# When a decoder layer scatters its routed rows: two groups of scatters moved up one slot, and three steps of the closing in another order

## The chip, the cores and the metric

The kernel runs on one core of a Trainium2 chip. The metric is the device time of one launch in microseconds, smaller is better. The engines are TensorE (PE in the profile), VectorE (DVE), ScalarE (ACT), GpSimd (POOL) and SyncE (SP), each with an instruction queue that it works through in order.

## The reference

One decoder layer over 4 batches of 512 tokens with 128 features, all in float32. Three blocks stand behind one another, each with a residual sum and a layer norm:

```
x = layernorm(x + self_attention(x))            # 16 heads, 4 key heads, rope, causal
x = layernorm(x + cross_attention(x, ctx))      # 16 heads, 77 keys, masked
x = layernorm(x + moe(x) + shared_expert(x))    # 8 experts, the best 2 of each token

logits = x @ gate_w                             # per token
top_v, top_i = top_k(logits, 2);  p = softmax(top_v)
moe(x) = sum over the 2 of p * (silu(x @ Wg[e]) * (x @ Wu[e])) @ Wd[e]
```

Each token has two experts, so there are 4 x 512 x 2 = 4096 pairs of a token and an expert.

## The kernel before, in words

**Units, slots, iterations.** Attention is worked in units: one batch and four heads that share a key head. There are 16 units of self-attention and then 16 of cross-attention, four to a batch. A slot (`slot`, a function of its own on each engine) takes one unit in: PE computes its scores, DVE their row maxima; in the next slots the unit gets its maxima transposed, its shifted scores and exponentials, and its products with the values. Four slots make an iteration. Iterations 0 to 3 take in self-attention, 4 to 7 cross-attention, and in iteration 8 the last units are only finished (on PE, ACT and DVE two slots, then the closing, which is written out by hand; on POOL four slots, of which only the first has an instruction, and then the closing).

**Tails.** When the four units of a batch are done, its tail n (1 to 4 self-attention, 5 to 8 cross-attention; a cross tail belongs to cross batch n - 4, here called batch 1 to 4) follows in the next iteration, spread over the slots: projection (`project`, L674) and residual sum on DVE (`residual`, L1241), statistics (`mean_var`, L1251), on POOL `inverse_std` (L1631 `var_eps`, L1633 `rstd`), on DVE `normalize` (L1259, writes `x_new`), on PE the transposes of `x_new` (`x_transpose`, L687), on ACT their copy `xnT` (L979).

**Routing of a batch.** After a cross tail PE computes the router's logits (`route_logits`, L693), DVE chooses the two best (`choose`), PE counts the pairs ahead of each (`rank_pairs`, L700 and L702), DVE works out the target rows (`place`, L1311 to L1323), puts the pair's number and weight into each row (`name_rows`, L1293; `weigh`, L1299 to L1305, whose last instruction is L1305 `early<-p_top,gap_e`), and ACT copies the rows for the second expert (`second_rows`, L1005). For batches 1 and 2 all this ends in the last slot (k = 3) of the iteration that also holds the tail; batch 3 is routed in the closing, between the last slots' work, and batch 4 at its end.

**Scatters.** When rows, weights and places of a batch are known (`rows_known`, three waits), POOL issues eight indirect DMAs (`scatter_rows`, L1663), one for each 128 pairs, which write the rows into `x_sorted` in DRAM, ordered by expert. The source buffer alternates between two halves; a batch writes its half when the scatter of two batches ago has landed. In the kernel before, batches 1 and 2 are scattered in the first slot (k = 0) of the iteration after their routing, behind `inverse_std` of the next tail (L1701 to L1703). Batches 3 and 4 are scattered after the last slot: two scatters of batch 3, `inverse_std` of tail 8, the other six, and then batch 4:

```
if k == 0 and last_tail.exists:
    inverse_std(last_tail.n)
if k == 0 and ... and last_tail.n - B > 1:
    rows_known(last_tail.n - B - 1)
    scatter_rows(last_tail.n - B - 1, range(QT * TOPK))
```

**What orders the work.** Every engine's order is written out by hand; engines wait for one another by semaphores. POOL waits for the last `mean_var` ahead of `inverse_std`; DVE's `normalize` waits for `rstd`, and the row maxima of the slot stand behind it in DVE's queue; PE's `x_transpose` stands in the second slot of the iteration after a cross tail (k = 1), behind the third chunk of scores and shifted scores, and waits for `x_new`.

**The closing.** On PE the values of the last unit (four heads, L636), the logits of batch 3, the transposes of the output, the shared expert's hidden layer (`shared_hidden`, L779) and down projection (`shared_down`, L789), the last projection (L678), the ranks. On DVE `choose(3)` in three steps with `norm` of the last unit (L1224 `recip`, L1232 `attn`) between the first and the second, `place`, `name_rows`, `weigh`, the shared product (`shared_hid`, L1450), the residual sum of tail 8. When all rows are scattered, SP loads the sorted rows tile by tile, the experts work through 39 tiles, and a last stage sums both pairs of each token and normalizes.

Of the kernel before, what the change touches and what calls it, by code (L numbers as in the profile page):

```python
# [18 lines left out]
B, S, D = 4, 512, 128  # L19
# [3 lines left out]
E, TOPK = 8, 2  # L23
I, IS = 352, 176
QT = S // P
# [120 lines left out]
def wait(eng, semaphore, value):  # L146

    if not isinstance(value, int) or value > 0:
        eng.wait_ge(semaphore, value)
# [40 lines left out]
def decoder(nc, xT, x, ctxT, ctx, mask, wq, wq_rot, wk, wk_rot, wv, wo, w_out, gate_w,  # L190
            w_gate, w_up, w_down, q_cos, q_sin, k_cos, k_sin, out):
    ctx_stack = ExitStack()
    with ctx_stack:
# [343 lines left out]
        def _(pe):  # L537
# [88 lines left out]
            def values(u, n):  # L626

                if n == 0:
                    pe.wait_ge(vu_ready, u.count(1, 1))
                    if not u.second:  # L630
                        wait(pe, o_out, u.pairs())
                    if isinstance(u.it, int):
                        wait(pe, v_ready, 1)
                if u.cross:
                    pe.wait_ge(p_ready, u.chunks(n + 1))
                    last = nc.tensor.matmul(ov[n * VW:(n + 1) * VW, :], v_unit[:, u.k, n, :],  # L636
                                            probs[:, u.off % 2, n * S:(n + 1) * S], start=not u.second, stop=bool(u.second),
                                            skip_group_check=True)
                else:
                    pe.wait_ge(p_masked, u.count(QT, n + 1))  # L640
                    w = S - n * P
                    for g in range(G):
                        a = SELF_J_COL[n] + g * w
                        last = nc.tensor.matmul(ov[g * VW:(g + 1) * VW, n * P:S], v_unit[:, u.k, n, :],  # L644
                                                probs[:, u.off % 2, a:a + w], start=(n == 0 and not u.second),
                                                stop=bool(n == QT - 1 and u.second),
                                                skip_group_check=True)
                if n == G - 1:
                    last.then_inc(pv_done, 1)
# [24 lines left out]
            def project(n, cross):  # L674
                pe.wait_ge(aT_out, n)
                to = oT if isinstance(n, int) and n == 2 * B else tb
                for i in range(QT):
                    last = nc.tensor.matmul(to[:, i * D:(i + 1) * D], attnT[:, i * P:(i + 1) * P],  # L678
                                            proj_sb[cross][:, :], start=True, stop=True)
                last.then_inc(y_ready, 1)  # L680
# [9 lines left out]
            def route_logits(n):  # L690
                pe.wait_ge(xnT_s, n - B)
                for i in range(QT):
                    last = nc.tensor.matmul(tb[:, i * E:(i + 1) * E], xnT[:, i * P:(i + 1) * P], gate_sb[:, :],  # L693
                                            start=True, stop=True)
                last.then_inc(lg_ready, 1)

            def rank_pairs(n):

                pe.wait_ge(chosen_s, 2 * (n - B))
                nc.tensor.matmul(tb[:, 0:QT * E], earlier[:, :], member[:, :], start=True, stop=False, skip_group_check=True)  # L700
                for m in range(1, QT + 1):
                    last = nc.tensor.matmul(tb[:, m * E:(QT + 1) * E], ones_bf[:, :], member[:, 0:(QT + 1 - m) * E],  # L702
                                            start=False, stop=(m == QT), skip_group_check=True)
                last.then_inc(ranked, 1)
# [64 lines left out]
            def shared_hidden(b, c):  # L769
                if (b, c) == (0, 0):  # L770
                    pe.wait_ge(down_loaded, 16 * (SHARED_N + HID_N))
                    pe.wait_ge(wlo_s, 4)
                    pe.wait_ge(s_used, UNITS * (SELF_N + CROSS_N))
                    pe.wait_ge(p_ready, UNITS * (SELF_N + CROSS_N))
                pe.wait_ge(x2_split, b + 2)
                wait(pe, h_ready, b * SHARED_N + c - 1)
                for w, bank in ((0, gb[c]), (1, ub[c])):
                    for n, (wt, xt) in enumerate(passes):
                        last = nc.tensor.matmul(bank[0:SHARED_W, :], wt[:, w, c * SHARED_W:(c + 1) * SHARED_W],  # L779
                                                xt[:, b, :], start=(n == 0), stop=(n == 2))  # L780
                last.then_inc(gu_ready, 1)
# [18 lines left out]
            slot(2 * B, 1)  # L800
            for g in range(G):
                values(Unit(2 * B, -1), g)
            route_logits(2 * B - 1)
            out_transpose(Unit(2 * B, -1))
            shared_hidden(0, 0)
            attn_transpose(2 * B, True)
            rank_pairs(2 * B - 1)
            shared_hidden(0, 1)
            project(2 * B, True)
            for c in range(SHARED_N):  # L810
                shared_down(0, c)
                shared_hidden(1, c)
# [341 lines left out]
        def _(dve):  # L1154
# [141 lines left out]
            def weigh(n):  # L1296

                dve.wait_ge(gape_s, n)
                nc.vector.tensor_scalar(gap_1[:, :], gap_e[:, :], 1.0, None, ALU.add).then_inc(rt, 1)  # L1299
                dve.wait_ge(rt, n * 5 - 1)  # L1300
                nc.vector.reciprocal(p_top[:, 0, :], gap_1[:, :]).then_inc(rt, 1)
                dve.wait_ge(rt, n * 5)
                weights = x_rows[:, rows_of(n), :, :, 2 * D + 2:ROW].bitcast(F32)
                nc.vector.tensor_copy(weights[:, :, 0, :], p_top[:, 0, :].unsqueeze(2))
                nc.vector.tensor_tensor(weights[:, :, 1, :], p_top[:, 0, :].unsqueeze(2), gap_e[:, :].unsqueeze(2),  # L1305
                                        ALU.mult).then_inc(weighed, 1)
# [140 lines left out]
            def shared_hid(b, c):  # L1447
                dve.wait_ge(silu_s, b * SHARED_N + c + 1)
                wait(dve, h_free, b * SHARED_N + c - 1)
                nc.vector.tensor_tensor(hid[0:SHARED_W, c, :], silu[0:SHARED_W, c, :], st[c][0:SHARED_W, :], ALU.mult  # L1450
                                        ).then_inc(h_ready, 1)
# [15 lines left out]
            place(n, n - 1)  # L1467
            name_rows(n, n - 1)
            weigh(n)
            shared_hid(0, 0)  # L1470
            for step in range(3):
                residual(2 * B, B - 1, step)
            shared_hid(0, 1)
            split_x(n)
# [71 lines left out]
        def _(pool):  # L1546
# [88 lines left out]
            def last_part(n):  # L1635

                pool.wait_ge(xmid, n)
                pool.tensor_tensor(xparts[:, 2, :], xrest[:, :], xparts[:, 1, :], ALU.subtract).then_inc(xlo, 1)
# [14 lines left out]
            def rows_known(n):  # L1653

                wait_apart(pool, rows_ready, n, passed)
                wait_apart(pool, weighed, n, passed)
                wait_apart(pool, pair_s, n * PAIR_STEPS, passed)

            def scatter_rows(n, pairs):

                for m in pairs:
                    i, r = m // TOPK, m % TOPK
                    pool.indirect_dma_start(x_sorted[:, :], bass.IndirectOffsetOnAxis(  # L1663
                        ap=pair_row[:, rows_of(n), m:m + 1], axis=0), x_rows[:, rows_of(n), i, r, :].bitcast(I32),
                        None).then_inc(x_scattered[rows_of(n)], 16)
# [25 lines left out]
            def slot(it, k, kind=None, before=None):  # L1691
                new, now = Unit(it, k, kind), Unit(it, k - 2, kind)
                tail, last_tail = Tail(it, kind), Tail(it, before, 1)
                if new.exists:
                    unit_values(new, it)
                later_q = isinstance(it, int) and it == 0 and 1 <= k < B
                if later_q:
                    without_first(k + 1)
                if k == 0 and last_tail.exists:
                    inverse_std(last_tail.n)  # L1700
                if k == 0 and last_tail.exists and last_tail.cross and last_tail.n - B > 1:  # L1701
                    rows_known(last_tail.n - B - 1)
                    scatter_rows(last_tail.n - B - 1, range(QT * TOPK))  # L1703
                for j in range(QT):
                    if now.exists and not now.cross:
                        mask_tile(now, j)
                    between_masks(it * BODY + k, j)
                if k == (3 if last_tail.spread else 1) and last_tail.exists and not last_tail.cross:
                    last_part(last_tail.n)
                if later_q:  # L1710
                    third(k + 1)
                if isinstance(it, int) and it == 0 and k < B - 1:
                    rotate(k + 2)
# [86 lines left out]
```

## Time and profile before

| what | us |
|---|---|
| median of three timed runs | 446.19 |
| the three runs | 446.1, 446.19, 449.98 |
| the profiled execution | 445.27 |
| its span in the profile | 443.5 |
| PE busy | 381.3 (86%) |
| DVE busy | 281.0 (63%) |
| ACT busy | 245.4 (55%) |
| POOL busy | 182.1 (41%) |

The profile is of one execution. Its span runs from the first to the last instruction and is 1.77 us shorter than that execution's own time. Busy shares are means over stages that differ; a stage is read from its own stretch of the timeline. Cross-attention ends at about 293 us, the closing at about 322 us, and the expert tiles run from there to about 414 us.

### The profile page before, as it was taken

The numbers are of one execution on the slowest core, as the hardware profiler recorded it, in microseconds if no ns is written. First come the engines' busy times: TensorE is split into PE (matmuls) and PEld (weight loads), VectorE is DVE, ScalarE is ACT, GpSimd is POOL, SyncE is SP. The second block draws the span as 40 slices with busy tenths as digits, with TensorE's granted clock in tenths as the row PEclk, the third lists the DMA queues.
The fourth block names the chain that finished last, engine by engine and source line by source line (L and its number), as shares of the span: only waits on it lengthen the run. The fifth ranks groups of instructions, "written<-read, shape, count | busy, mean of one in ns | idle before, by whom it ended". The sixth has DMA issues, their size and how long they took to land.

```text
span 443.5 us, 9727 instructions
## 1 busy us (share of the span) xinstructions
PE 381.3 (86%) x2955; PEld 214.3 (48%) x2956; DVE 281.0 (63%) x783; ACT 245.4 (55%) x497; POOL 182.1 (41%) x308
## 2 busy tenths in 40 slices
PE   8988999997999899988999797899869999999500
PEld 3534344443344444442445444456537877778400
DVE  6388688879887878761576777667913343444172
ACT  1103477666566566565677767574405655656324
POOL 3634443655463423243011107177702444444443
PEclk9899999998899999996999999899988999999955
DMA  6572036331122212014562213011112222221162
GB/s 208 194 200 70 29 91 196 105 105 41 50 92 60 66 50 85 27 55 107 150 145 89 75 37 95 6 44 42 50 48 56 62 60 60 65 60 36 37 213 72
DMA packets 30751, 36.94 MB, mean 83 GB/s; under 512 B 4701, under 2 KB 24301, under 8 KB 30589
## 3 DMA queue, kind: packets, MB, share of 16 engines
q1 hardware_dynamic: 20856, 24.17, 18.5%
q10 hardware_dynamic: 7589, 7.65, 6.0%
q0 software_dynamic: 2272, 4.69, 3.2%
q8 instruction: 19, 0.31, 0.3%
q14 instruction: 15, 0.12, 0.1%
HBM read 24.55 MB, written 11.77 MB: 82 GB/s over the span
## 4 chain that ended last, share of the span: by engine, by line
PE 57%; DVE 14%; POOL 7%; issue 7%; DMA 7%; ACT 5%; SPq 1%; ACTq 0%; POOLq 0%; DVEq 0%
PE ov L644 7%; DVE neg_max L1391 7%; PE sc L586 7%; PE mT L858 6%; PE st L622 5%; PE sc L843 5%; PE st L843 4%; POOL x_sorted L1663 3%; PE ov L636 3%; ACT probs L963 3%; DMA Q<-q_rows 2%; PE sc L589 2%; PE st L615 2%; PE mT L541 2%; PE tb L678 2%
## 5 line engine op out<-in xcount | busy, mean ns | idle before, releaser
L1391 DVE TENSOR_REDUCE neg_max<-sc 128x1 f32<-128x384 f32 (+4 forms) x240 | 136.9, 595 | 60.5 <-PE sc L589 29.9
L963 ACT ACTIVATE probs<-st 128x512 f32<-128x512 f32 (+1 forms) x176 | 94.0, 559 | 60.4 <-PE st L622 57.8
L1626 POOL TENSOR_SCALAR_AFFINE_SELECT probs<-probs 128x512 f32<-128x512 f32 x64 | 41.3, 646 | 79.2 <-ACT probs L963 78.4
L586 PE MATMUL sc<-K,Q 72*128 72x128 bf16 (+3 forms) x256 | 65.8, 308 | 8.3 <-DVE neg_max L1391 7.1
L622 PE MATMUL st<-Q,K 75*128 75x512 bf16 (+3 forms) x256 | 65.3, 308 | 3.9 <-ACT probs L963 2.9
L1728 POOL DMA_INDIRECT y_pairs<-probs,t_at x39 | 37.4, 960 | 59.3 <-ACT probs L1125 58.7
L958 ACT ACTIVATE probs<-st 77x512 f32<-77x512 f32 x64 | 37.4, 594 | 27.0 <-PE st L617 26.7
L644 PE MATMUL ov<-probs,v_unit 128*32 128x128 f32 (+3 forms) x512 | 47.6, 464 | 1.0 <-POOL probs L1626 1.0
L586 PEld LDWEIGHTS sc<-K,Q 72*128 72x128 bf16 x256 | 20.7, 97 | 52.7 <-DVE neg_max L1391 43.6
L589 PE MATMUL sc<-causal,ident_bf 128*128 128x128 bf16 (+2 forms) x176 | 43.6, 248 | 0.0
L1500 DVE COPY t_at<-early 128x2 uint32<-128x2 uint32 x39 | 7.0, 179 | 55.3 <-PE tb L835 55.3
L1115 ACT ACTIVATE probs<-sc 128x352 f32<-128x352 f32 x39 | 18.1, 464 | 38.0 <-PE st L843 38.0
L1663 POOL DMA_INDIRECT x_sorted<-early,pair_row x32 | 31.6, 986 | 10.5 <-issue 8.5
L622 PEld LDWEIGHTS st<-Q,K 75*128 75x128 bf16 x256 | 22.3, 100 | 24.5 <-ACT probs L963 11.6
L858 PE MATMUL mT<-wd_sb,probs 128*128 x234 | 32.9, 277 | 0.8 <-ACT probs L1125 0.7
L858 PEld LDWEIGHTS mT<-wd_sb,probs 128*128 128x128 f32 x234 | 29.5, 194 | 1.3 <-issue 1.3
L843 PE MATMUL sc<-w_hi,early 128*128 x78 | 25.2, 323 | 5.0 <-DVE probs L1506 3.2
L580 PEld LDWEIGHTS sc<-early,Q 128*128 128x128 bf16 x256 | 15.1, 100 | 21.0 <-issue 7.9
L843 PE MATMUL st<-w_hi,early 128*128 x78 | 25.1, 322 | 0.0
L615 PE MATMUL st<-Q,early 128*128 128x512 bf16 x64 | 24.8, 387 | 0.0
L1506 DVE TENSOR_TENSOR probs<-probs,st 128x352 f32<-128x352 f32 x39 | 20.3, 521 | 2.5 <-ACT probs L1115 1.5
L580 PE MATMUL sc<-early,Q 128*128 128x77 bf16 x256 | 20.0, 202 | 1.3 <-DMA Q<-q_rows 1.2
(247 smaller groups left out, 690.7 us busy)
## 6 DMA issues: line engine op xcount, KB each, us to landing
Q<-q_rows SPq DMA_DIRECT2D x32, 288.0 KB
early<-x_sorted SPq DMA_DIRECT2D x39, 65.0 KB, 1.8
probs<-y_pairs SPq DMA_DIRECT2D x8, 256.0 KB, 5.1
q_rows<-xparts SPq DMA_DIRECT2D x12, 128.0 KB, 2.8
early<-in_w_gate ACTq DMA_DIRECT2D x2, 748.0 KB, 5.6
early<-in_w_up ACTq DMA_DIRECT2D x2, 748.0 KB, 4.7
k_rows<-parts SPq DMA_DIRECT2D x3, 384.0 KB, 2.9
K<-k_rows SPq DMA_DIRECT2D x16, 72.0 KB
```

The source lines that it names most:

```text
L586: nc.tensor.matmul(bank[:, n * w:(n + 1) * w], Q[0:ROWS, u.k, g, i * P:(i + 1) * P], K[0:ROWS, u.k, 0:w], start=(n == 0), stop=False, skip ...
L589: last = nc.tensor.matmul(diag, ident_bf[:, :], causal[:, 0:len(heads), :], start=False, stop=True, skip_group_check=True)
L622: last = nc.tensor.matmul(bank[:, n * w:(n + 1) * w], K[0:ALL_ROWS, u.k, j * P:(j + 1) * P], Q[0:ALL_ROWS, u.k, g, j * P:S], start=True, s ...
L644: last = nc.tensor.matmul(ov[g * VW:(g + 1) * VW, n * P:S], v_unit[:, u.k, n, :], probs[:, u.off % 2, a:a + w], start=(n == 0 and not u.se ...
L843: last = nc.tensor.matmul(bank[:, 0:I], t_xT[:, x.half, m * P:(m + 1) * P], wt[:, w, bass.ds(e * I + IS, I)], start=(m == 0 and wt is w_hi ...
L858: last = nc.tensor.matmul(yb[:, 0:D], t_hT[x.half][:, j * P:(j + 1) * P], wd_sb[:, bass.ds(e * HID_N + j, 1), :].rearrange("p a d -> p (a ...
L958: nc.scalar.activation(probs[0:SK, u.off % 2, c * S:(c + 1) * S], bank[0:SK, :], ACT.Exp, scale=float(D) ** -0.5).then_inc(p_ready, 1)
L963: nc.scalar.activation(probs[:, u.off % 2, a:a + w], bank[:, 0:w], ACT.Exp, scale=float(HD) ** -0.5).then_inc(p_ready, 1)
L1391: nc.vector.tensor_reduce(to, of, AX_X, ALU.max, negate=True).then_inc(s_used, 1)
L1626: pool.affine_select(out=diag, in_=diag, compare_op=ALU.is_ge, fill=0.0, base=0, pattern=[[0, G], [1, P]], channel_multiplier=-1).then_inc ...
L1663: pool.indirect_dma_start(x_sorted[:, :], bass.IndirectOffsetOnAxis(ap=pair_row[:, rows_of(n), m:m + 1], axis=0), x_rows[:, rows_of(n), i, ...
L1728: pool.indirect_dma_start(y_pairs[:, :], bass.IndirectOffsetOnAxis(ap=t_at[:, x.n, 0:1], axis=0), t_y[:, x.n, :], None).then_inc(y_stored[ ...
```

## The change

Three edits. On POOL the scatters of batches 1 and 2 move from the first slot of the next iteration to the last slot (k = 3) of the iteration in which the batch is routed and its rows are named. On PE, in the closing, the logits of batch 3 come after the first two heads of values in place of after all four, and the last projection comes ahead of the second shared hidden chunk. On DVE the residual sum of tail 8 comes ahead of the first shared product.

```diff
             for g in range(G):
                 values(Unit(2 * B, -1), g)
-            route_logits(2 * B - 1)
+                if g == 1:
+                    route_logits(2 * B - 1)
             out_transpose(Unit(2 * B, -1))
             shared_hidden(0, 0)
             attn_transpose(2 * B, True)
             rank_pairs(2 * B - 1)
+            project(2 * B, True)
             shared_hidden(0, 1)
-            project(2 * B, True)
...
             weigh(n)
+            residual(2 * B, B - 1, 0)
             shared_hid(0, 0)
-            for step in range(3):
+            for step in (1, 2):
                 residual(2 * B, B - 1, step)
...
                 if k == 0 and last_tail.exists:
                     inverse_std(last_tail.n)
-                if k == 0 and last_tail.exists and last_tail.cross and last_tail.n - B > 1:
-                    rows_known(last_tail.n - B - 1)
-                    scatter_rows(last_tail.n - B - 1, range(QT * TOPK))
...
+                if k == 3 and last_tail.exists and last_tail.cross and last_tail.n - B < B - 1:
+                    rows_known(last_tail.n - B)
+                    scatter_rows(last_tail.n - B, range(QT * TOPK))
```

POOL's queue from the last slots of iteration 6 to the closing, before (`var_eps` and `rstd` are `inverse_std`, `x_sorted` the scatters, `v_unit` the copy of a unit's values; a number behind x counts equal rows):

```order
L1613 COPY v_unit<-ctx_sb 128x4x8 x4
L1631 TENSOR_SCALAR var_eps<-mean_var 128x4
L1633 TENSOR_TENSOR rstd<-var_eps,minus_half 128x4
L1663 DMA x_sorted<-early,pair_row 18304x130 x8
L1613 COPY v_unit<-ctx_sb 128x4x8 x3
L1631 TENSOR_SCALAR var_eps<-mean_var 128x4
L1633 TENSOR_TENSOR rstd<-var_eps,minus_half 128x4
L1663 DMA x_sorted<-early,pair_row 18304x130 x10
```

and after the change:

```order
L1615 COPY v_unit<-ctx_sb 128x4x8 x3
L1665 DMA x_sorted<-early,pair_row 18304x130 x8
L1615 COPY v_unit<-ctx_sb 128x4x8
L1633 TENSOR_SCALAR var_eps<-mean_var 128x4
L1635 TENSOR_TENSOR rstd<-var_eps,minus_half 128x4
L1615 COPY v_unit<-ctx_sb 128x4x8 x3
L1665 DMA x_sorted<-early,pair_row 18304x130 x8
L1633 TENSOR_SCALAR var_eps<-mean_var 128x4
L1635 TENSOR_TENSOR rstd<-var_eps,minus_half 128x4
L1665 DMA x_sorted<-early,pair_row 18304x130 x2
```

Each group of eight now stands ahead of the next tail's two instructions, the first of them also ahead of one copy of values; the two that are left behind the second pair are the first of batch 3.

PE's queue in the closing, the difference between both kernels (`tb<-gate_sb,xnT` are the logits, `ov<-probs,v_unit` the values; - is before, + after):

```order
-L636 MATMUL ov<-probs,v_unit 32x512 x4
+L636 MATMUL ov<-probs,v_unit 32x512 x2
 L693 MATMUL tb<-gate_sb,xnT 128x8 x4
+L636 MATMUL ov<-probs,v_unit 32x512 x2
 L655 MATMUL oT<-ident,o_sb 128x128 x4
```

Two heads of values moved behind the logits, and so nearer to the transposes of the output that wait for them.

## Rows read from the trace of the kernel before

**Rows 1.** The page: its head.

```profile
span 443.5 us, 9727 instructions
```

**Rows 2.** Chain of waits, 255 to 326 us: start us, us, what.

```profile
267.04 0.61 DVE x_new L1259 x2
...
268.04 0.52 DVE x_new L1259 x2
...
268.61 0.66 PE tb L687 x4
...
290.85 0.44 PE tb L687 x4
...
291.72 1.73 PE ov L636 x8
293.45 1.00 PE tb L693 x8
...
295.07 0.27 DVE recip L1224
...
299.15 0.08 DVE early L1305
...
321.72 2.29 DMA x_sorted<-early,pair_row
```

**Rows 3.** Timeline of POOL, 238 to 326 us: start us, us, instruction, [idle before].

```profile
265.54 0.27 POOL L1631 TENSOR_SCALAR var_eps<-mean_var 128x4 f32<-128x4 f32 x1 [8.14 <-DVE mean_var L1251]
265.90 1.04 POOL L1633 TENSOR_TENSOR rstd<-var_eps,minus_half 128x4 f32<-128x4 f32 x1
267.14 1.24 POOL L1663 DMA_INDIRECT x_sorted<-early,pair_row  x1 [0.20 <-issue]
...
276.28 0.96 POOL L1663 DMA_INDIRECT x_sorted<-early,pair_row  x1 [0.30 <-issue]
...
289.07 1.12 POOL L1663 DMA_INDIRECT x_sorted<-early,pair_row  x1 [0.20 <-issue]
...
298.08 0.96 POOL L1663 DMA_INDIRECT x_sorted<-early,pair_row  x1 [0.30 <-issue]
299.99 0.96 POOL L1663 DMA_INDIRECT x_sorted<-early,pair_row  x1 [0.95 <-DVE early L1305]
...
302.25 0.84 POOL L1631 TENSOR_SCALAR var_eps<-mean_var 128x4 f32<-128x4 f32 x1
```

**Rows 4.** Timeline of DVE, 238 to 300 us.

```profile
239.91 0.68 DVE L1241 TENSOR_TENSOR z<-tb,x_all 128x512 f32<-128x512 f32 x1
...
259.71 0.16 DVE L1305 TENSOR_TENSOR early<-p_top,gap_e 128x4 f32<-128x4 f32 x1
...
262.06 0.68 DVE L1241 TENSOR_TENSOR z<-tb,x_all 128x512 f32<-128x512 f32 x1
...
283.74 0.16 DVE L1305 TENSOR_TENSOR early<-p_top,gap_e 128x4 f32<-128x4 f32 x1
...
287.04 0.38 DVE L1251 BATCH_NORM_AGGREGATE mean_var<-stats 128x2 f32<-128x6 f32 x4
...
289.16 1.12 DVE L1259 TENSOR_SCALAR x_new<-z,mean_var,rstd 128x128 f32<-128x128 f32 x4
```

**Rows 5.** Timeline of PE, 277 to 300 us.

```profile
277.32 0.19 PE L700 MATMUL tb<-member,earlier 128*128 128x32 bf16 x1 [1.85 <-DVE member L1286]
...
298.60 1.05 PE L678 MATMUL oT<-wout_sb,attnT 128*128 128x128 f32 x8
```

**Rows 6.** Timeline of ACT, 277 to 300 us.

```profile
292.25 0.57 ACT L979 COPY xnT<-tb 128x512 f32<-128x512 f32 x1
```

**Rows 7.** Windows: us, busy of each engine, PEclk, DMA share, GB/s.

```profile
278.00:280.00 2.00, 2.00 (x13) 0.45 (x12) 1.60 (x6) 1.05 (x2) 0.00 (x0) 0.57 0.00 0
280.00:282.00 2.00, 2.00 (x16) 1.27 (x13) 1.08 (x2) 0.43 (x1) 0.00 (x0) 0.58 0.00 0
330.00:332.00 2.00, 1.69 (x6) 0.97 (x7) 0.40 (x1) 0.00 (x0) 0.00 (x0) 0.50 0.25 62
```
## The prediction

> **What bounds the kernel now.** I read the page first, for the span, then the chain of waits from 255 us on, then the timelines of POOL, DVE and of all engines around the closing, and last the windows, for TensorE's clock. The span is 443.5 us [rows 1]; the profiled execution took 445.27 us, so 1.77 us lie outside the span, and the median of the three timed runs is 446.19 us, 0.92 us more. I add the change to both alike.
>
> The chain [rows 2] is to be read as a list of what had no slack. In it stands, for cross batch 2 (tail 6, iteration 7), the row of the normalization, DVE x_new at 267.04, and behind it the transposes of x_new on PE at 268.61. So the layer norm of a cross batch is on the path in the slots that follow it. The same pattern stands once more for batch 3 (tail 7): x_new at 289.16 [rows 4], its transposes at 290.85, the values, the logits at 293.45, `recip` at 295.07, the weights at 299.15, and at the end of the stretch the last scatter's DMA at 321.72 [rows 2]. Nothing in this list is far from its neighbour: what is late by a microsecond at one row is late at all that follow.
>
> What makes x_new possible is `rstd`, two small instructions of POOL (`var_eps` and a power), which wait for `mean_var`. On POOL's timeline [rows 3] they end at 265.90 + 1.04 = 266.94, and DVE starts x_new 0.1 us later, at 267.04: POOL is waited for there. For batch 3 x_new starts at 289.16, when DVE has ended what stood before it. In both places the eight scatters of the batch before come right behind `rstd`: 267.14 to 276.28 + 0.96 = 277.24 (10.1 us), and 289.07 to 298.08 + 0.96 = 299.04 (10.0 us). The eight are issued 1.26 to 1.30 us apart, one after the other, and POOL can do nothing else meanwhile. They cost the path nothing now: the first batch's lie over slots in which POOL has little to do, and the second's end at 299.04, just ahead of the weights of batch 3, which end at 299.15 + 0.08 = 299.23 and which the next scatters (299.99) have to wait for anyway.
>
> **The scatters, part by part.** The number of scatters stays 32; the edit moves 16 of them on POOL's in-order queue. Those of batch 1 go from behind `rstd` of batch 2 to ahead of a copy into `v_unit` and of that `rstd`; those of batch 2 likewise go ahead of `rstd` of batch 3. Each group waits for the weights of its own batch, then holds POOL for 10 us. POOL's other duty in the slot, `rstd`, is queued behind it, DVE's x_new waits for that, DVE's row maxima stand behind x_new in DVE's queue, and PE's transposes wait for x_new.
>
> First group: the weights of batch 1 end at 259.71 + 0.16 = 259.87 [rows 4]. From the end of the weights to the first scatter it takes 299.99 - 299.23 = 0.76 us [rows 2, 3]. So the scatters start at 260.64 and end 10.0 us later, at 270.64. Behind them come one copy of values into `v_unit` (an estimate of 0.2 us) and `var_eps` with `rstd`: 1.40 us where they ran unhindered (265.54 to 266.94), 2.0 us where they came straight behind a scatter (`var_eps` at 302.25 has 0.84 us in place of 0.27 [rows 3]; with the power's 1.04 and 0.1 between). I take 1.4, as that copy stands between; `rstd` ends at 272.25 in place of 266.94. **5.3 us** late (5.3 to 5.9). PE's transposes started at 268.61 as soon as x_new had ended, at 268.04 + 0.52 = 268.56 [rows 2], and the work behind is held by engines in order, so all of it is passed on.
>
> Second group, in the times of before, without the first delay (it shifts all alike): the weights of batch 2 end at 283.90 [rows 4], the scatters run from 284.67 to 294.67, and `mean_var` of batch 3 has been there since 287.04 + 0.38 = 287.42 [rows 4]. No copy stands between here, so I take 2.0 us: `rstd` ends at 296.67, x_new starts at 296.75 in place of 289.16, 7.6 us late. The transposes started at 290.85, when x_new had ended at 290.28, so 0.55 us of this was slack: **7.05 us** (6.4 to 7.1).
>
> What is gained in the closing is nothing: POOL is free of the second group earlier, but it ended 0.2 us ahead of the wait for the next weights as it was. The later scatters, 10 and then 8 with `rstd` between, stay as they are, 1.27 us apart.
>
> **The clock.** Both stalls leave PE without work: from about 268 us for 5.3 us and from 290.7 for some 6.5. After PE's wait of 1.85 us for `member`, which ended at 277.32 [rows 5], the two stretches from 278 to 282 show a mean granted clock of 0.57 and 0.58 [rows 7], between the levels of 1.2 and 2.4 GHz; at the head of the tile stage 330 to 332 shows 0.50, the lower level. What such a stretch costs can be read in two ways. By the windows, 4 us at 0.575 lose 4 x 0.425 = 1.7 us. By DVE's rows, from the residual sum to the weights it was 259.71 - 239.91 = 19.80 us in iteration 6, without such a stretch, and 283.74 - 262.06 = 21.68 us in iteration 7, with it: 1.9 us more [rows 4]. The work just after each stall is mostly PE's (transposes, values and logits stand in the chain there). I take 1.7 us for each stall, **3.4 us** in all; the bounds are 0, should the later low stretch only move forward, and 3.0 each, if it takes in 6 us at the 0.50 of the tile stage.
>
> **The edits in the closing.** Logits between values: xnT is ready at 292.25 + 0.57 = 292.82 [rows 6], the logits started at 293.45, behind all four heads of values. With heads 2 and 3 behind them they can start at about 292.87, 0.58 us earlier. But the 1.73 us of values for four heads [rows 2] then end a logits' length later: two heads (0.87 us) behind 292.87 + 1.00 give 294.74 in place of 293.45. ACT's copy of the output, PE's transposes of it and DVE's `recip` follow; on DVE `recip` and the product stand between the first step of the choice and the others. A copy like that of xnT (0.57), four transposes like those at 290.85 (0.44) and three hand-overs of 0.05 put `recip` at 295.90 to 295.95, where it was at 295.07 [rows 2]. So everything behind it, the choice of batch 3 included, is **0.85 us** later (bounds: 0.6 earlier, if the choice counted alone, and 1.3 later).
>
> The last projection behind the ranks starts 1.2 us earlier than 298.60 [rows 5], but its reader, the residual sum, stands on DVE behind the weights, which end at 299.23; it moves ahead by one instruction, to 299.23, and the shared product that it changed places with comes in between it and the statistics. The statistics come after both as before: 0 us (0.1 either way). PE's shared down-projection gets its input 0.6 us later, which the wait for the last x_new covers, as `rstd` of the last tail still stands behind two scatters on POOL; if that cover is gone it costs up to 0.6.
>
> **A rule weighed.** The first scatter beside DVE's x_new took 1.24 us (267.14) and 1.12 us (289.07), against 0.96 for those after it [rows 3]: a stretch of 0.28 us at most. The Trainium skill, SBUF — State Buffer, under "SBUF: two separate sides", has it that descriptors for a DMA from GpSimd's queue cannot be written while VectorE holds the port pair that the two share, and gives ~620 ns against ~3100 ns beside a VectorE copy. By that figure eight scatters in a slot full of DVE work would take 25 us, an estimate from that page; the rows here agree with the direction alone.
>
> **Sum.** 5.3 + 7.05 + 0.85 + 3.4 = 16.6 us. Against the profiled execution 445.27 + 16.6 = 461.9 us; against the median 446.19 + 16.6 = 462.8 us, which is my forecast: slower by 3.7%. A difference under about 1% (4.5 us) would not be told from no change here.
>
> **Rivals.** (a) The same two stalls, but without a lower clock after them: 446.19 + 13.2 = 459.4 us. For it speaks that a low stretch follows at 278 as it is, which a new one could replace; against it, that both stalls are longer than the wait ahead of that stretch. 18%. (b) Only one stall is passed on, as the pipeline of slots makes good the first before the closing, where all waits are counted anew: 7.05 + 0.85 + 1.7 give 455.8 us. Against it: PE and DVE stand in the chain without a break. 8%. (c) Not slower: POOL is what ends the closing. The chain has scatters from 299.99 to 321.72, so a POOL that comes 10 us earlier to batch 3, with logits 0.6 and a projection 1.2 us earlier, would give 446.19 - 1.8 = 444.4 us. It decides from the point where `rstd` is ready before x_new is wanted, that is where eight scatters hold POOL for under 5.6 us (259.87 to 265.54, when `var_eps` starts now) in place of 10. Against it stand the 1.26 us between scatters, every time; 6%. (d) Scatters beside DVE's work all stretch as the first did: 16 x 0.28 = 4.5 us more, 467.3 us. 6%. What the Trainium skill's page SBUF — State Buffer states, as told above, points that way, and further. The forecast itself has 62%.
>
> **How the numbers follow.** The forecast with its own bounds reaches from 459.4 (no lower clock) to 466.5 (3.0 us for each low stretch, the slower `rstd`). With (b) partly and (d) partly taken in I give 456.5 to 467. Faster by over 1%: 3%, within 1%: 3% (both from c), slower: 94%.
>
> **What would show it.** In the profile after: eight scatters from about 260.6, `rstd` of batch 2 ending near 272.3, x_new waiting for POOL by 5 us and then by 7; PE idle ahead of both transposes of x_new; slices of PEclk under 9 behind them; logits ahead of two heads of values and `recip` of the closing about 5 us behind the transposes, where it was 4.2. From the first batch-3 scatter to the end the profile should be what it was. The forecast is wrong if `rstd` is issued on time, if POOL waits for `mean_var` as now (8.14 us ahead of 265.54 [rows 3]), or if the first scatters of batch 3 start before about 312 us.

## The result: slower by 17.2 us, where 16.6 were forecast

The median of four runs is 463.64 us (461.5 to 466.34), against 446.45 us before; the ratio is 1.037 with a 95% interval of 1.0294 to 1.0445. The forecast was 462.8 us. Executions of one kernel differ by several microseconds here, and the profiles of three of the experiments (a0, e1, e5) were taken in executions over 1.5% above the fastest of their kernel, so the kernels are compared below by stretches of the trace, of which spans are no part.

The head of the page after the change:

```profile
span 464.6 us, 9696 instructions
...
PE 382.9 (82%) x2924; PEld 215.9 (46%) x2956; DVE 281.4 (61%) x783; ACT 245.8 (53%) x497; POOL 182.0 (39%) x308
```

PE's busy time is nearly what it was, the span 21.1 us longer. 4.7 us of that lie ahead of the edits: the residual sum of tail 5 starts at 244.62 where it started at 239.91 [rows 4], and no instruction before it has moved. From there to the start of the last scatter it was 321.72 - 239.91 = 81.81 us [rows 2, 4]; now it is 342.18 - 244.62 = 97.56 us, **15.75 us more**. What follows the start of the last scatter is 464.6 - 342.18 = 122.42 us against 443.5 - 321.72 = 121.78, 0.64 us longer.

POOL's timeline (start us, us, instruction, idle before it) shows the first link of the chain:

```profile
265.56 1.24 POOL L1665 DMA_INDIRECT x_sorted<-early,pair_row  x1 [10.28 <-DVE early L1306]
...
274.68 0.96 POOL L1665 DMA_INDIRECT x_sorted<-early,pair_row  x1 [0.30 <-issue]
275.64 0.22 POOL L1615 COPY v_unit<-ctx_sb 128x32 f32<-128x32 f32 x1
275.83 0.25 POOL L1633 TENSOR_SCALAR var_eps<-mean_var 128x4 f32<-128x4 f32 x1
276.16 1.05 POOL L1635 TENSOR_TENSOR rstd<-var_eps,minus_half 128x4 f32<-128x4 f32 x1
...
295.64 1.12 POOL L1665 DMA_INDIRECT x_sorted<-early,pair_row  x1 [10.12 <-DVE early L1306]
...
304.64 0.96 POOL L1665 DMA_INDIRECT x_sorted<-early,pair_row  x1 [0.30 <-issue]
305.64 0.24 POOL L1633 TENSOR_SCALAR var_eps<-mean_var 128x4 f32<-128x4 f32 x1
305.96 1.04 POOL L1635 TENSOR_TENSOR rstd<-var_eps,minus_half 128x4 f32<-128x4 f32 x1
320.41 1.10 POOL L1665 DMA_INDIRECT x_sorted<-early,pair_row  x1 [13.40 <-DVE early L1306]
...
342.18 0.96 POOL L1665 DMA_INDIRECT x_sorted<-early,pair_row  x1 [0.30 <-issue]
```

Eight scatters run from 265.56 to 275.64, straight behind the weights, then the copy into `v_unit`, then `var_eps` and `rstd`, which end at 277.21; the second group from 295.64 to 305.60, with `rstd` ending at 307.00. POOL no longer waits for `mean_var` ahead of either `var_eps`, where the row of before had 8.14 us [rows 3]. Behind the second group there is an idle stretch of 13.40 us ahead of batch 3's first scatter: POOL was early there, and nothing came of it.

DVE's timeline has the next link, the waits of x_new, and the stations of each tail (z is the residual sum, L1306 the last step of the weights):

```profile
244.62 0.68 DVE L1242 TENSOR_TENSOR z<-tb,x_all 128x512 f32<-128x512 f32 x1
...
264.44 0.16 DVE L1306 TENSOR_TENSOR early<-p_top,gap_e 128x4 f32<-128x4 f32 x1
...
266.79 0.68 DVE L1242 TENSOR_TENSOR z<-tb,x_all 128x512 f32<-128x512 f32 x1
...
277.32 0.60 DVE L1260 TENSOR_SCALAR x_new<-z,mean_var,rstd 128x128 f32<-128x128 f32 x2 [5.76 <-POOL rstd L1635]
...
286.68 0.18 DVE L1269 COPY logits<-tb 128x32 f32<-128x32 f32 x1
...
294.70 0.16 DVE L1306 TENSOR_TENSOR early<-p_top,gap_e 128x4 f32<-128x4 f32 x1
296.51 0.69 DVE L1242 TENSOR_TENSOR z<-tb,x_all 128x512 f32<-128x512 f32 x1 [1.65 <-PE tb L678]
...
307.12 1.11 DVE L1260 TENSOR_SCALAR x_new<-z,mean_var,rstd 128x128 f32<-128x128 f32 x4 [6.77 <-POOL rstd L1635]
...
313.04 0.19 DVE L1269 COPY logits<-tb 128x32 f32<-128x32 f32 x1 [0.45 <-PE tb L693]
...
315.37 0.36 DVE L1225 RECIPROCAL recip<-oT 128x32 f32<-128x32 f32 x1 [1.73 <-PE oT L655]
```

x_new waits 5.76 us and then 6.77 us for POOL; [rows 2, 4] have these instructions at 267.04 and 289.16. PE's waits in the stretch from 255 to 345 us (us in total, times, longest) carry it on:

```profile
PE tb L687 <- DVE x_new L1260: 12.5, 2, 6.3
PE tb L700 <- DVE member L1287: 4.0, 4, 1.6
```

The two transposes themselves, on PE's timeline:

```profile
278.88 1.12 PE L687 MATMUL tb<-ident,x_new 128*128 128x128 f32 x4 [6.21 <-DVE x_new L1260]
...
308.28 1.11 PE L687 MATMUL tb<-ident,x_new 128*128 128x128 f32 x4 [6.33 <-DVE x_new L1260]
```

They wait 6.21 and 6.33 us for x_new. The first of them comes 278.88 - 266.79 = 12.09 us behind its residual sum, where it was 268.61 - 262.06 = 6.55 [rows 2, 4]; the second 308.28 - 296.51 = 11.77 us, where in the timelines of the kernel before (DVE, then PE) it was 290.69 - 285.41 = 5.28:

```profile
285.41 0.69 DVE L1241 TENSOR_TENSOR z<-tb,x_all 128x512 f32<-128x512 f32 x1 [1.51 <-PE tb L678]
290.69 0.60 PE L687 MATMUL tb<-ident,x_new 128*128 128x128 f32 x4
```

So the stalls are 5.54 and 6.49 us. They then cost clock (windows: us, busy of each engine, PEclk, DMA share, GB/s):

```profile
278.00:280.00 2.00, 1.12 (x8) 1.06 (x9) 1.21 (x4) 0.00 (x0) 0.00 (x0) 0.50 0.00 0
282.00:284.00 2.00, 2.00 (x15) 0.98 (x17) 0.48 (x1) 1.94 (x5) 0.00 (x0) 0.50 0.50 129
306.00:308.00 2.00, 0.00 (x0) 0.00 (x0) 0.89 (x4) 0.00 (x0) 1.01 (x1) 0.50 0.10 33
310.00:312.00 2.00, 2.00 (x6) 0.24 (x5) 0.10 (x1) 1.58 (x3) 0.00 (x0) 0.55 0.00 0
312.00:314.00 2.00, 1.99 (x14) 1.06 (x12) 1.16 (x6) 0.00 (x0) 0.00 (x0) 1.00 0.00 0
```

0.50 is the lower level of 1.2 GHz. PE had done nothing from 272.7 to 278.9 us and from 302.0 to 308.3 us, and both times it takes up its work at this level; it is at 1.00 again from about 284.5 and from about 312 us on.

All kernels of this study, by starts of the same instructions in their timelines (z5, z6 and z7 are DVE's residual sums of tails 5, 6 and 7; then the first transpose of tail 7's x_new on PE and the last scatter on POOL), in us. From z5 to z6 each has 22.15 to 22.18:

| kernel | z6 to z7 | z7 to transposes | transposes to last scatter | z5 to last scatter |
|---|---|---|---|---|
| before | 23.35 | 5.28 | 31.03 | 81.81 |
| after | 29.72 | 11.77 | 33.90 | 97.56 |
| a0, after again | 29.50 | 11.76 | 33.78 | 97.21 |
| e1, scatters only | 28.94 | 11.76 | 35.22 | 98.09 |
| e3, batch 1 only | 29.27 | 5.28 | 31.14 | 87.87 |
| e11, batch 2 only | 23.23 | 11.87 | 33.10 | 90.37 |
| e4, four ahead | 22.13 | 6.67 | 31.06 | 82.03 |
| e13, six ahead | 25.90 | 9.21 | 34.07 | 91.35 |
| e5, products in stalls | 27.19 | 11.76 | 33.91 | 95.04 |
| e14, the same again | 27.19 | 11.78 | 32.45 | 93.59 |
| e2, closing only | 23.45 | 5.28 | 32.39 | 83.29 |
| e7, logits only | 21.85 | 5.28 | 32.36 | 81.65 |
| e8, projection, residual | 23.44 | 5.28 | 31.06 | 81.94 |
| e12, products at member | 21.83 | 5.28 | 31.00 | 80.28 |

### The profile page after: what moved, and what is told of

It is laid out like the page before. It is cut to its first block, busy times and chain, and to the rows that moved or that the text cites. A ratio compares the mean times of both kernels' runs of the same rounds, so it can differ in the third digit from the quotient of the medians.

```text
span 464.6 us, 9696 instructions
## 1 busy us (share of the span) xinstructions
PE 382.9 (82%) x2924; PEld 215.9 (46%) x2956; DVE 281.4 (61%) x783; ACT 245.8 (53%) x497; POOL 182.0 (39%) x308
## 3 DMA queue, kind: packets, MB, share of 16 engines
q1 hardware_dynamic: 20856, 24.17, 17.2%
HBM read 24.55 MB, written 11.77 MB: 78 GB/s over the span
## 4 chain that ended last, share of the span: by engine, by line
PE 50%; DVE 17%; DMA 9%; POOL 8%; issue 8%; ACT 5%; SPq 1%; ACTq 0%; POOLq 0%; DVEq 0%
PE ov L644 7%; DVE neg_max L1392 7%; PE sc L586 6%; PE mT L859 5%; PE st L622 5%; POOL x_sorted L1665 5%; PE sc L844 4%; PE st L844 4%; DMA Q<-q_rows 3%; ACT probs L964 2%; PE ov L636 2%; PE sc L589 2%; DMA K<-k_rows 2%; PE ov L852 1%; PE oT L852 1%
## 5 line engine op out<-in xcount | busy, mean ns | idle before, releaser
L586 PE MATMUL sc<-K,Q 72*128 72x128 bf16 (+3 forms) x256 | 66.8, 312 | 12.3 <-DVE neg_max L1392 6.6
L589 PE MATMUL sc<-causal,ident_bf 128*128 128x128 bf16 (+2 forms) x163 | 39.4, 242 | 0.0
L615 PE MATMUL st<-Q,early 128*128 128x512 bf16 x52 | 20.7, 399 | 0.1
```

What stands on the lines that cost most here:

```text
L586: nc.tensor.matmul(bank[:, n * w:(n + 1) * w], Q[0:ROWS, u.k, g, i * P:(i + 1) * P], K[0:ROWS, u.k, 0:w], start=(n == 0), stop=False, skip ...
L589: last = nc.tensor.matmul(diag, ident_bf[:, :], causal[:, 0:len(heads), :], start=False, stop=True, skip_group_check=True)
```

## The experiments

**Which edit costs the time.** The changed kernel was run again beside one with the scatters' edit alone, the closing undone:

```diff
-                if g == 1:
-                    route_logits(2 * B - 1)
+            route_logits(2 * B - 1)
...
-            project(2 * B, True)
             shared_hidden(0, 1)
+            project(2 * B, True)
...
-            residual(2 * B, B - 1, 0)
             shared_hid(0, 0)
-            for step in (1, 2):
+            for step in range(3):
```

Expected of the changed kernel: 

> The changed kernel once more, beside the others. Theory (two stalls of 5.5 and 6.5 us behind the scatters, 0.85 us from the logits' new place, 2 to 3 us of lower clock): 460 to 465 us. Its last scatter should start 15.5 to 16 us later than in the kernel before, counted from the residual sum of tail 5, whatever the head of the program took.

Expected of the scatters alone: 

> Only the scatters of batches 1 and 2 move; the closing on PE and DVE stands as before. Theory: nearly all of the loss, 0.85 us less than the changed kernel: 15.5 to 16.4 us above the kernel before. Rival (the closing's edits carry a share of their own, of some 4 us): under 13 us above it.

465.39 and 464.54 us, against 448.13 us for the kernel before on that chip; the ratios of both are 1.0334 (1.0239 to 1.0429 and 1.0258 to 1.0411). The stretch of the changed kernel came again within 0.35 us (15.40 us over the kernel before, 0.1 under what was expected). The scatters carry most of the loss, 15.0 us by the middle of e1's ratio; its interval reaches down to 11.6 us, so the times alone do not shut out the rival, a share of some 4 us for the closing. The traces of the next runs do. That the closing's edits add 0.85 us cannot be seen in these times. (e1's long way from the transposes to the last scatter, 35.22 us, is of a profile in which PE stayed at the lower clock until 320.8 us, 9.4 us behind the transposes; no other one has that, and nothing is read from it.)

**One stall at a time.** In e3 only batch 1's scatters move, in e11 only batch 2's; both have the closing of before.

```diff
 # e3
+                if k == 0 and last_tail.exists and last_tail.cross and last_tail.n - B > 2:
+                    rows_known(last_tail.n - B - 1)
+                    scatter_rows(last_tail.n - B - 1, range(QT * TOPK))
...
-                if k == 3 and last_tail.exists and last_tail.cross and last_tail.n - B < B - 1:
+                if k == 3 and last_tail.exists and last_tail.cross and last_tail.n - B == 1:
 # e11: == 2 in both conditions
```

Expected of batch 1 alone: 

> Only batch 1's scatters move; batch 2's stay behind rstd, the closing as before. Theory: the first stall alone, 5.5 us, and 0.7 us net of lower clock (2.5 us lost behind the stall, 1.85 us of the later low stretch not there any more): 6.2 us above the kernel before, x_new of the next tail waiting 5.5 us for POOL. Rival (pipeline makes the first stall good): under 2 us. Rival (the lower clock comes on top, the later stretch stays): 8 us.

Expected of batch 2 alone: 

> Only batch 2's scatters move ahead of rstd of batch 3; batch 1's stay, the closing as before. Theory: the second stall alone, 6.5 us to the transposes of x_new, and 1.5 to 4 us of lower clock behind it (the later the clock comes back, the more): 8 to 10.5 us above the kernel before, and with batch 1 alone (6.1 us by the traces) the whole of the change. Rival (the two stalls share a cause and the second is shorter without the first): under 5 us.

e3 took 453.38 us (ratio 1.0099, 1.0044 to 1.0154), e11 455.31 us against 446.45 (ratio 1.0259, 1.02 to 1.0319). By the traces e3 is 87.87 - 81.81 = 6.06 us longer, e11 90.37 - 81.81 = 8.56 us, both as the theory had it. Together these are 14.62 of the 15.75 us of the changed kernel, which leaves 1.13 us for the closing's edits and not the rival's 4. In e3 the whole loss lies between z6 and z7, the rest is as before to 0.1 us; in e11 z7 stands where it did, and the loss begins behind it. Nothing made the first stall good, and the second was as long without the first (11.87 us to the transposes, 11.77 with it). e11 has the low stretch behind the second stall, but not the closing's edits: its 33.10 us from the transposes to the last scatter stand against 33.90 with them, 0.8 us for the logits' new place also beside the lower clock.

**How many scatters ahead.** Four, or six, in the slot that names the rows, the others behind `rstd`; the closing of before.

```diff
 # e4; e13 has 6 in place of QT
                 if k == 0 and last_tail.exists:
                     inverse_std(last_tail.n)
+                if k == 0 and last_tail.exists and last_tail.cross and last_tail.n - B > 1:
+                    scatter_rows(last_tail.n - B - 1, range(QT, QT * TOPK))
...
-                    scatter_rows(last_tail.n - B, range(QT * TOPK))
+                    scatter_rows(last_tail.n - B, range(QT))
```

Expected of four: 

> Four scatters of batches 1 and 2 in the slot that names the rows, the other four behind rstd as before; closing as before. Theory (POOL is held 5.0 us in place of 10): rstd of batch 2 0.3 us late, that of batch 3 2.0 us, of which 0.55 is slack: 1.8 us above the kernel before, no lower clock behind the first. Rival (any scatter ahead costs the whole stall, as the rows' landing is waited for): 10 us and more above it.

Expected of six: 

> Six scatters of batches 1 and 2 in the slot that names the rows, two behind rstd; closing as before. Theory (POOL is held 7.5 us, 1.26 us per scatter): rstd of batch 2 2.9 to 3.0 us late against the residual sum (4 ahead gave 0.5, 8 gave 5.5), the transposes of batch 3's x_new 3.9 us late, and some of the lower clock: 7 to 10 us above the kernel before. Rival (the stall is all or nothing): as with eight, 15 us and more.

DVE's x_new with four ahead (z and x_new of tail 6, then of tail 7):

```profile
264.55 0.68 DVE L1241 TENSOR_TENSOR z<-tb,x_all 128x512 f32<-128x512 f32 x1
...
270.01 0.60 DVE L1259 TENSOR_SCALAR x_new<-z,mean_var,rstd 128x128 f32<-128x128 f32 x2 [0.70 <-POOL rstd L1633]
...
286.68 0.69 DVE L1241 TENSOR_TENSOR z<-tb,x_all 128x512 f32<-128x512 f32 x1 [1.65 <-PE tb L678]
...
292.08 1.22 DVE L1259 TENSOR_SCALAR x_new<-z,mean_var,rstd 128x128 f32<-128x128 f32 x4 [1.57 <-POOL rstd L1633]
```

and with six:

```profile
271.12 0.60 DVE L1259 TENSOR_SCALAR x_new<-z,mean_var,rstd 128x128 f32<-128x128 f32 x2 [3.22 <-POOL rstd L1633]
...
296.96 1.22 DVE L1259 TENSOR_SCALAR x_new<-z,mean_var,rstd 128x128 f32<-128x128 f32 x4 [4.10 <-POOL rstd L1633]
```

x_new waits 0.70 and 1.57 us for POOL with four ahead, 3.22 and 4.10 with six, 5.76 and 6.77 with eight. From four to eight that is 1.27 us for each scatter in tail 6 and 1.30 in tail 7, about the distance of 1.26 to 1.27 us at which POOL issues them. The stall is what is left when POOL's hold outlasts the wait for `mean_var`: with four it begins. The time of four ahead was 447.48 us against 447.83 (ratio 1.0015, 0.9974 to 1.0056), no difference, where 1.8 us were expected: 1.4 us are there, from z7 to the transposes, but z6 to z7 is 1.2 us shorter: the low stretch of before at 278 us is not in this profile, which is at 1.00 from 250 to 302 us. Six ahead is 9.5 us longer by the trace, as expected; its runs took 460.11 us (454.29 to 464.6, ratio 1.0388, 1.0308 to 1.0467), more than that, and the profiled one is the shortest of them. What the longer ones had in addition no profile shows.

**The clock.** The changed kernel got work for PE in both stalls (e5, and e14 again); and the kernel before got work in the wait for `member`, which comes ahead of its low stretch.

```diff
 # e5, e14
             def x_transpose(n, cross):
+                if isinstance(n, int) and n in (2 * B - 2, 2 * B - 1):
+                    pe.wait_ge(z_done, n)
+                    for _ in range(24):
+                        nc.tensor.matmul(tb[:, :], ident_bf[:, :], causal[:, :, :].rearrange("p g t -> p (g t)"), start=True, stop=True)
                 pe.wait_ge(ln_done, n)
 # e12, on the kernel before
                     if c == 0 and k == 3 and last_tail.exists and last_tail.cross:
+                        pe.wait_ge(rt, (last_tail.n - B) * 5 - 4)
+                        for _ in range(8):
+                            nc.tensor.matmul(tb[:, :], ident_bf[:, :], causal[:, :, :].rearrange("p g t -> p (g t)"), start=True, stop=True)
                         rank_pairs(last_tail.n)
```

Expected of products in the stalls: 

> The changed kernel with 24 constant products (5.2 us at the full clock) on PE ahead of each of the two transposes of x_new, behind a wait for the residual sum, so that PE works in the stalls. Theory: granted clock 1.00 behind both stalls; the second gains 2 us, the first 0.7 us (2.5 us gained, 1.85 us given back where the later stretch runs low again): 2 to 3 us under the changed kernel. Rival (the clock costs nothing here, other engines end the chain): the same time within 0.5 us.

Expected of the second run of it: 

> The kernel with products in both stalls once more, for a second profile, as its timed runs (453 to 460 us) lay 8 us under the changed kernel's and its profile only 2.3 us from the residual sum of tail 5 to the last scatter. If the gain is made behind the stalls, that stretch is under 93 us in this profile (97.6 in the changed kernel, 95.0 in the first profile of this one); if the runs differ elsewhere (waits for the first rows, low stretches at the head of the tile stage), it is 95 us again and the residual sum of tail 5 comes before 244 us or the last scatter is followed by under 120 us.

Expected of products at `member`: 

> The kernel before with 8 constant products on PE (1.7 us) in the wait for member, in iterations 6 and 7. Theory (the low stretch at 278 to 282 us costs 1.5 to 1.9 us): no low stretch there, and 1.2 to 1.7 us less from the residual sum of tail 6 to that of tail 7. Rival (the clock costs nothing, as other engines end the chain there): no change in that stretch.

The products took 457.33 and 459.4 us (ratios 1.0145, 1.0068 to 1.0223, and 1.0297, 1.023 to 1.0364). Beside the first the changed kernel had 465.39 us (1.0334, 1.0239 to 1.0429), so e5 is faster than it; e14's interval overlaps with that of the changed kernel's 463.64 us (1.0294 to 1.0445), and there the gain is read from the trace alone. In the second profile the windows behind both stalls (275 to 279, 304 to 306) are at full clock:

```profile
275.00:277.00 2.00, 2.00 (x21) 1.32 (x22) 1.43 (x6) 0.85 (x2) 0.00 (x0) 1.00 0.00 0
277.00:279.00 2.00, 2.00 (x19) 0.83 (x17) 0.39 (x2) 2.00 (x5) 0.21 (x1) 1.00 0.50 117
304.00:306.00 2.00, 1.99 (x12) 1.11 (x12) 1.17 (x6) 0.48 (x1) 0.00 (x0) 1.00 0.00 0
```

From z6 to z7 both profiles have 27.19 us, 2.53 less than the changed kernel: the first stall's gain was larger than expected, as the low stretch behind the wait for `member` did not come back. Behind the second stall the first profile gained nothing, as it had a low stretch from 314.4 to 317.7 us instead; the second had none and gained 33.90 - 32.45 = 1.45 us. So it ended at 93.59 us, 3.97 less than the changed kernel, between the two cases of its expectation. The first profile was of an execution 9.5 us longer than the second (465.87 against 456.36): 7.47 us of that lay ahead of z5 (248.10 there, 240.63 here) and 1.45 behind the second stall. The rival, that the clock costs nothing, falls with both. That e5's timed runs lie 8 us under the changed kernel's is more than the 3.97 us that any trace shows, and the rest stays unexplained.

In the kernel before with products at `member` (PE's timeline, then windows) the low stretch of [rows 7] is gone:

```profile
276.52 1.89 PE L731 MATMUL tb<-causal,ident_bf 128*128 128x512 bf16 x8
278.52 0.19 PE L700 MATMUL tb<-member,earlier 128*128 128x32 bf16 x1
```

```profile
278.00:280.00 2.00, 1.90 (x25) 0.72 (x23) 1.86 (x11) 0.57 (x2) 0.93 (x4) 1.00 0.10 33
280.00:282.00 2.00, 2.00 (x24) 1.07 (x17) 2.00 (x5) 1.19 (x5) 0.00 (x0) 1.00 0.00 0
```

z6 to z7 fell from 23.35 to 21.83, by 1.52 us, in the range that was expected. The time is 444.92 against 446.45 us with a ratio of 0.9984 (0.9944 to 1.0025): a gain of 1.5 us in the trace that the timed runs do not resolve.

**The closing alone.** Each on the kernel before: all three edits (e2), the logits (e7), projection and residual (e8).

```diff
 # e7
-            route_logits(2 * B - 1)
+                if g == 1:
+                    route_logits(2 * B - 1)
 # e8
+            project(2 * B, True)
             shared_hidden(0, 1)
-            project(2 * B, True)
...
+            residual(2 * B, B - 1, 0)
             shared_hid(0, 0)
-            for step in range(3):
+            for step in (1, 2):
```

Expected of all three: 

> Only the three steps of the closing change; the scatters stay where they were. Theory (norm and with it the choice of batch 3 come a logits' length later): 0.85 us above the kernel before (0.6 to 1.3). Rival (logits 0.6 and projection 1.2 us earlier count): up to 1.8 us under it.

Expected of the logits: 

> Only the logits of batch 3 stand between the values. Theory: 0.85 us above the kernel before, recip of the closing 0.85 us later against the transposes of x_new, logits 0.6 us earlier. Rival: 0.6 us under it.

Expected of projection and residual: 

> Only the last projection behind the ranks and the residual sum first. Theory: no change within 0.2 us, mean_var of tail 8 where it was against the weights of batch 3. Rival: up to 1.2 us under the kernel before.

448.22, 447.66 and 446.72 us against 447.83: ratios of 1.0004 (0.9954 to 1.0053), 0.9964 (0.9915 to 1.0012) and 0.9988 (0.9949 to 1.0026), none told from no change. The traces tell them apart, from the transposes of tail 7 to the last scatter: 32.39, 32.36 and 31.06 us against 31.03. Kernels whose closing is that of before agree to 0.14 us there (31.00 to 31.14, where PE is at full clock). So the logits cost 1.33 us, just past the upper bound of 1.3, and the other two nothing. The stations of e7, on all engines:

```profile
292.74 1.05 PE L636 MATMUL ov<-probs,v_unit 128*32 128x512 f32 x4
...
293.97 1.06 PE L693 MATMUL tb<-gate_sb,xnT 128*128 128x8 f32 x8 [0.17 <-ACT xnT L980]
...
294.95 1.05 PE L636 MATMUL ov<-probs,v_unit 128*32 128x512 f32 x4
...
296.05 0.59 ACT L970 COPY o_sb<-ov 128x512 f32<-128x512 f32 x1 [1.62 <-PE ov L636]
...
296.69 0.66 PE L655 MATMUL oT<-ident,o_sb 128*128 128x128 f32 x4 [0.69 <-ACT o_sb L970]
...
297.39 0.36 DVE L1225 RECIPROCAL recip<-oT 128x32 f32<-128x32 f32 x1 [1.72 <-PE oT L655]
```

The logits start 2.19 us behind the transposes (291.78), which is 0.5 earlier than before; the two other heads end at 296.00, ACT's copy at 296.64, PE's transposes of it at 297.35, and `recip` starts 5.61 us behind the transposes of x_new, where it was 4.30. DVE waits 1.72 us for it with the rest of the choice queued behind.

## Why the prediction held, and which of its terms missed

The chain that was forecast is the chain that is there: POOL held by eight scatters, `rstd` behind them, DVE's x_new, PE's transposes, each in order. By its terms:

- First stall, 5.3 us: measured 5.54. The scatters began 265.56 - 264.60 = 0.96 us behind the weights, not 0.76.
- Second stall, 7.05 us: measured 6.49. The step that failed is "no copy stands between here, so I take 2.0 us" for `var_eps` and `rstd` straight behind a scatter: they took 307.00 - 305.64 = 1.36 us, `var_eps` 0.24 and not 0.84. The one row from which 0.84 was taken did not stand for the place; in the profile after, `var_eps` of tail 8, at the place of that row, takes 0.47.
- Logits, 0.85 us: the step was mis-sized, 1.33 us with PE at full clock (e7). The 0.87 us for two heads and 0.44 us for the transposes came from the chain, whose pieces begin where the piece before ends; the instructions themselves take 1.05 and 0.66 us in the rows of e7 above, and nothing overlaps them there. Projection and residual, 0 us: measured 0.03. The sign that `recip` would come about 5 us behind the transposes was missed: it comes 5.61 us behind them in e7, and 315.37 - 308.28 = 7.09 us in the changed kernel, where PE is at the lower clock on the way.
- Clock, 3.4 us: each stall did bring a low stretch, taken at 1.7 us. Behind the first it cost 2.53 us (the copy of the logits on DVE starts 286.68 - 278.88 = 7.80 us behind the transposes, where it was 273.88 - 268.61 = 5.27), behind the second 1.45 us (e14); in e11, with the closing of before, the second costs 33.10 - 31.03 = 2.07 us, so logits and low clock do not simply add up. What the sum left out is that 1.5 us of low stretch were already paid in the kernel before, behind the wait for `member`, and are not there after the change: z6 to z7 grew by 6.37 us, 0.83 more than the stall. The net is 0.83 + 1.45, some 2.3 us. The prediction had this as a bound ("should the later low stretch only move forward"), and it happened for one of the two.

The sum of the measured terms, 5.54 + 0.83 + 6.49 + 2.87 (transposes to last scatter, logits and clock together), is 15.73 us, against a forecast of 16.6. Second stall and clock were taken too high, first stall and logits too low, and a part of these misses cancels: that the sum lies within 0.9 us is in part luck. So is the closeness of the medians, which differ by 17.2 us: 0.64 us behind the last scatter stand in the one profile, and what is left is within what executions of one kernel differ by. One addition of the prediction does not come out: its upper end of 466.5 us from 3.0 us for each low stretch and the slower `rstd` is 462.8 + 2.6 + 0.6 = 466.0, and nothing hangs on it.

Of the rivals, (a) no lower clock is out by the windows and by e14; (b) one stall made good, by e3 and e11; (c) that POOL ends the closing, by 13.40 us of idle POOL ahead of batch 3's scatters. Its deciding point of 5.6 us of hold was too generous, though: it left no room for the 0.96 us from the weights to the first scatter and for 0.2 us of the copy, so the point is at about 4.5 us, and e4, whose four scatters hold POOL for 5.0 us, is already 0.5 us late. (d) Stretched scatters are out, as only the first of each group took 1.24 and 1.12 us, exactly as before, the other fourteen 0.95 or 0.96.

The prediction put these two longer scatters down to DVE's x_new beside them. The runs do not bear that out: in the changed kernel x_new comes over 11 us behind them, DVE is idle for the first 0.8 us of either (until 266.39 and 296.51), and they take 1.24 and 1.12 us all the same. What makes the first one longer stays open. No scatter here took POOL over 1.24 us; the ~3100 ns that the Trainium skill gives on SBUF — State Buffer, under "A bandwidth-pool intuition that's wrong (but worth ruling out)", for a DMA from GpSimd's queue beside a VectorE copy were not met by any of them.

## What to carry to other kernels

Work that holds an in-order engine for long should stand behind the short step that others wait for, even where its inputs are ready earlier: 20 us of scatters held up nothing behind `rstd` and cost 12 us ahead of it. When such a block has to move, count how much of it fits into the wait that the engine has anyway (here nearly four of eight), and read the price of each further piece from its issue distance. Here the delay of an engine on which TensorE waits cost twice, once as the stall (5.54 and 6.49 us) and once as a stretch at the lower clock (2.53 and 1.45 us); but a low stretch that was there before went, and then only the difference counts.

## What the runs showed that was not expected

A low stretch of the granted clock is worth about 1.5 us in the kernel before, and it is not in every profile: it stands in those of before, e2, e8 and e11 behind a wait for `member` of 1.83 to 1.86 us, and is missing in e7, whose wait is 1.84 us, and in e4 with 1.46. Why it differs stays open.

The start of z5 lies between 239.91 and 248.49 us in kernels that are identical up to there, which is more than the 1.8 us that rival (c) gave to the edits of the closing. PE's wait for the first rows of Q (none in the profile of before, up to 3.4 us in the others) is a part of it, not all: e3 waited 3.2 us and has z5 at 241.44, e5 3.4 us and has it at 248.10. In e5 the granted clock was 0.86 and 0.80 from 150 to 160 and from 160 to 170 us, where it was 1.00 in e3.
